# A new opening for a graph-and-experts kernel, and its 127-row transfers cut in two

**Profile.** How to read it: one execution, slowest core, us unless ns; L and a number is a source line. 1 busy time by engine, 2 the same in 40 slices (tenths; PEclk the granted TensorE clock), 3 DMA queues, 4 the chain that set the end, 5 groups by cost and what they waited for, 6 DMA issues and landing times. The chain is left out here.

```text
span 494.4 us, 12031 instructions
## 1 busy us (share of the span) xinstructions
PE 423.0 (86%) x2640; PEld 281.8 (57%) x2640; DVE 452.0 (91%) x3171; ACT 342.2 (69%) x557; POOL 282.1 (57%) x592
## 2 busy tenths in 40 slices
PE   0558999999999999999999999999999999995221
PEld 0338666656665667556665667656666666662100
DVE  5457889999999999999999999999999999999960
ACT  1654666877888778877888778777788779652440
POOL 3570323457656665667566665667656666556460
PEclk9969999999999999999999999999999999997855
DMA  8948704442244423453254423542245410000000
GB/s 276 330 177 300 275 23 162 161 160 83 89 172 172 132 66 143 170 161 97 81 170 170 136 72 132 170 170 95 85 160 170 161 41 20 14 11 12 11 11 21
DMA packets 20207, 62.53 MB, mean 126 GB/s; under 512 B 2209, under 2 KB 16596, under 8 KB 16596
## 3 DMA queue, kind: packets, MB, share of 16 engines
q1 hardware_dynamic: 20180, 62.24, 36.7%
HBM read 55.42 MB, written 3.41 MB: 119 GB/s over the span
## 5 line engine op out<-in xcount | busy, mean ns | idle before, releaser
L945 PE MATMUL agg_ps<-hi,mask 128*128 128x257 f16 x676 | 154.4, 275 | 9.4 <-DVE mask L659 9.4
L944 PE MATMUL agg_ps<-lo,mask 128*128 128x256 f16 x650 | 147.3, 275 | 3.0 <-DVE lo L682 2.9
L547 ACT ACTIVATE sim_sb<-sim_ps,wsim_scale 128x512 f32<-128x512 f32 x104 | 71.1, 684 | 56.6 <-PE sim_ps L986 53.9
L761 DVE MATCH_REPLACE8 rest<-s,sim_sb 128x128 f32<-128x128 f32 x416 | 110.0, 275 | 0.0
L756 DVE MAX8 s<-sim_sb 128x8 f32<-128x128 f32 x416 | 89.5, 277 | 0.8 <-ACT sim_sb L547 0.7
L986 PE MATMUL sim_ps<-wsim_hi,x2t_hi 128*128 128x512 f16 x208 | 80.2, 385 | 11.2 <-POOL x2t_lo L417 9.6
L766 DVE MAX8 s<-rest 128x8 f32<-128x128 f32 x416 | 89.5, 277 | 0.0
L986 PE MATMUL sim_ps<-wsim_lo,x2t_hi 128*128 128x512 f16 x208 | 79.8, 384 | 0.0
L986 PE MATMUL sim_ps<-wsim_hi,x2t_lo 128*128 128x512 f16 x208 | 79.6, 383 | 0.0
L945 PEld LDWEIGHTS agg_ps<-hi,mask 128*128 128x128 f16 x676 | 68.3, 101 | 18.2 <-issue 9.9
L944 PEld LDWEIGHTS agg_ps<-lo,mask 128*128 128x128 f16 x650 | 64.2, 99 | 11.3 <-issue 3.7
(11 more groups left out here) (115 smaller groups left out, 765.5 us busy)
## 6 DMA issues: line engine op xcount, KB each, us to landing
raw<-in_adj_t SPq DMA_DIRECT2D x26, 1664.0 KB, 7.1
xs_cur<-xs SPq DMA_DIRECT2D x26, 128.0 KB, 6.9
x_cur<-in_x SPq DMA_DIRECT2D x25, 128.0 KB, 6.6
out_x<-out_sb SPq DMA_DIRECT2D x25, 128.0 KB, 5.9
xs<-in_x SPq DMA_DIRECT2D x3, 768.0 KB, 6.3
x<-in_wq_t SPq DMA_DIRECT2D x1, 2048.0 KB, 13.4
x<-in_keys_t SPq DMA_DIRECT2D x1, 1024.0 KB, 16.9
xs<-in_x SPq DMA_DIRECT2D x1, 896.0 KB, 7.1
```

The lines of the kernel that those rows point to most:

```text
L547: act.activation(sim_sb[:, b, 4 * g:4 * g + 4], sim_ps[g % 2][:], ACT.Copy, scale=wsim_scale[:, 2:3]).then_inc(sim_ready, 1)
L761: done[k] = signal(dve.match_replace(rest[:, k], best[k][:, 0:8], sim_sb[:, b, q], TAKEN), sb_)
L944: pe.matmul(agg_ps[b][:, 0:D], mask[:, b, c], lo[:, c], start=False, stop=False)
L945: mm = pe.matmul(agg_ps[b][:, 0:D + 1], mask[:, b, c], hi[:, c, 0:D + 1], start=(c == 0), stop=(c == T - 1))
```

**Starting point.**

| | before |
|---|---|
| time, median of 3 | 496.51 us |
| span of the profiled execution | 494.4 us |
| VectorE (DVE) busy | 452.0 us, 91% |
| TensorE (PE) busy | 423.0 us, 86% |
| ScalarE (ACT) busy | 342.2 us, 69% |
| GpSimd (POOL) busy | 282.1 us, 57% |
| VectorE busy from 120 to 400 us | 279.09 of 280 us |

**Reference program.**

```python
mask = (adj > 0)
deg = sum(mask, axis=1)
agg = mask @ x_hat / max(deg, 1)                      # x_hat = layernorm(x)
x1 = x + relu(concat([x_hat @ W_self + b_self, agg @ W_nb + b_nb]) @ W_comb + b_comb)

y = layernorm(x1)
q = y @ W_q                                           # 2 x 8 heads x 128
sim = einsum("pbnhd,hkpd->pbnhk", q, keys)            # 16 rows of 128 keys for each row of x
sx, sy = top_16(sim[0]), top_16(sim[1])
scores, pk_idx = top_16(sx[:, None] + sy[None, :])    # of the 256 sums of each head
h = gelu(einsum("bnd,bnhkd->bnhk", y, down_embed[pk_idx])) * softmax(scores)
out = x1 + einsum("bnhk,bnhkd->bnd", h, up_embed[pk_idx])
```

**Modification.** x is loaded in groups of 4, 6, 6, 6 and 4 tiles; the first four of them are issued ahead of the small weights. ScalarE normalises groups 0 to 2 and VectorE groups 3 and 4. The first adjacency tile comes in two pieces, and W_q and the keys in quarters. Each quarter of the folded key matrix stays in PSUM, in the banks of the similarities, the aggregates or the output; VectorE takes its largest absolute value there, TensorE spreads it over the partitions, each quarter has a scale of its own, and both fp16 halves are read straight out of PSUM. The self part of tile 0 is turned and multiplied ahead of its aggregation, and that aggregation does the high halves of a group before the low ones. The work of tiles 0 to 2 that used to be the loop's first step (i = -1) is written out, and the loop begins at i = 0 on TensorE, ScalarE and VectorE. On ScalarE the masks of tiles 2 and 3 stand in that written order; on VectorE the statistics of tile 1 stand behind the whole ranking of tile 0 (before: behind its second quarter). Every transfer of the last tile's 127 rows (x, its copy for the residual, the output) is issued as 112 and 15 rows.

```diff
 
-    GROUPS = [(T * g // 4, T * (g + 1) // 4) for g in range(4)]
+    GROUPS = [(0, 4), (4, 10), (10, 16), (16, 22), (22, T)]
+    ON_ACT, ON_DVE = (0, 1, 2), (3, 4)
+    CH = 13
+    EVEN = LAST // 16 * 16
+    LAST_PARTS = [(0, EVEN), (EVEN, LAST)]
...
-
-        h_ps, wt_ps = tp2_ps[:, D:D + S], up_ps[0:S, D:D + P]
+        agg_ps = [agg_banks[:, b] for b in range(2)]
+        sim_ps = [sim_banks[:, b].rearrange("p (a k) -> p a k", k=KEYS) for b in range(2)]
+        ob_ps, up_ps = out_banks[:, 0, 0:D], out_banks[:, 1]
...
+                    for r0, r1_ in LAST_PARTS:
+                        sp.dma_start(xs[r0:r1_, T - 1, :],
+                                     x[(T - 1) * P + r0:(T - 1) * P + r1_, :]).then_inc(x_in[g], 16)
...
+            def load_first_raw():
+                sp.dma_start(raw[:, 0, 0:CH], adj_t[0][:, 0:CH]).then_inc(raw_first, 16)
+                sp.dma_start(raw[:, 0, CH:T], adj_t[0][:, CH:T]).then_inc(raw_loaded[0], 16)
+
+            def load_quarter(g):
+                sp.dma_start(wq_in[:, QUARTERS[g]], wq_t[:, QUARTERS[g]]).then_inc(fold_in[g], 16)
+                sp.dma_start(keys_in[:, QUARTERS[g]], keys_t[:, QUARTERS[g]]).then_inc(fold_in[g], 16)
...
+                if type(t) is int and t == T - 1:
+                    for r0, r1_ in LAST_PARTS:
+                        sp.dma_start(out[t * P + r0:t * P + r1_, :], out_sb[r0:r1_, b]).then_inc(stored[b], 16)
+                else:
+                    sp.dma_start(out[bass.ds(t * P, P), :], out_sb[:, b]).then_inc(stored[b], 16)
...
             load_x(0)
             load_x(1)
-            load_small()
             load_x(2)
             load_x(3)
-            load_raw(0, 0)
-            sp.dma_start(wq_in, wq_t).then_inc(fold_in, 16)
-            sp.dma_start(keys_in, keys_t).then_inc(fold_in, 16)
+            load_small()
+            load_x(4)
+            load_first_raw()
+            load_quarter(0)
+            sp.wait_ge(filled, 6)
             load_cur(0, 0)
+            load_quarter(1)
             load_raw(1, 1)
+            load_quarter(2)
+            load_quarter(3)
+            load_cur(1, 1)
             sp.dma_start(down_sb[:], down_t.rearrange("(c p) s -> p c s", p=P)).then_inc(expert_in, 16)
             sp.dma_start(up_sb[:], up).then_inc(expert_in, 16)
             spread_bias()
+            for ready in xs_ready:
+                sp.wait_ge(ready, 1)
             tiles_loop(sp, -3, T + 2, (-3, 5), step)
...
             rstd_of_x(0)
             rstd_of_x(1)
-            low_of_x(0)
             rstd_of_x(2)
+            low_of_x(1)
             rstd_of_x(3)
+            rstd_of_x(4)
             low_of_x(2)
-            residual(0, 0)
+            split_bias()
             rstd_of(0)
-            low_of_x2t(0)
-            pool.wait_ge(mask_rest, 3)
+            mask_part(1, 1)
+            mask_part(2, 0)
             tiles_loop(pool, -1, T + 1, (-2, 4), step)
...
             def high_of_wsim(g):
 
-                if g == 0:
-                    act.wait_ge(scale_step, 2)
-                act.activation(wsim_hi[:, :, g * 512:(g + 1) * 512], wsim[:, :, g * 512:(g + 1) * 512], ACT.Copy,
-                               scale=wsim_scale[:, 1:2]).then_inc(hi_split, 1)
+                act.wait_ge(scale_step, 2 * g + 2)
+                act.activation(wsim_hi[:, :, g * 512:(g + 1) * 512], fold_ps[g][:], ACT.Copy,
+                               scale=wsim_scale[:, g, 1:2]).then_inc(hi_split, 1)
...
@@ -620,30 +667,40 @@
                 if live(4):
                     mask_of(i + 4, b)
 
-            high_of_x(0)
-            normalise_x(1)
-            high_of_x(1)
+            for g in ON_ACT:
+                normalise_x(g)
+                high_of_x(g)
             keep_wab()
-            high_of_x(2)
-            normalise_x(3)
-            high_of_x(3)
+            keep_cvec()
+            for g in ON_DVE:
+                high_of_x(g)
+            keep_self()
             mean(0, 0)
-            keep_wsim(0)
-            keep_wsim(1)
-            keep_lhs(0)
-            keep_wsim(2)
-            keep_wsim(3)
+            keep_neighbours()
             relu(0)
-            for n in range(4, PH // 2):
-                keep_wsim(n)
+            high_of_wsim(0)
             normalise(0)
-            for g in range(4):
-                high_of_wsim(g)
-                if g == 0:
-                    keep_x2t(0)
-                if g == 3:
-                    mean(1, 1)
-            tiles_loop(act, -1, T + 1, (-2, 4), step)
+            keep_x2t(0)
+            high_of_wsim(1)
+            keep_sim(0, 0, 0)
+            high_of_wsim(2)
+            keep_sim(0, 0, 1)
+            mask_inv(2, 0, 0)
+            keep_sim(0, 0, 2)
+            high_of_wsim(3)
+            mask_inv(2, 0, 1)
+            mean(1, 1)
+            keep_lhs(1)
+            keep_sim(0, 0, 3)
+            relu(1)
+            mask_of(2, 0)
+            keep_h(0, 0)
+            normalise(1)
+            keep_x2t(1)
+            mask_inv(3, 1, 0)
+            mask_inv(3, 1, 1)
+            mask_of(3, 1)
+            tiles_loop(act, 0, T + 1, (-2, 4), step)
 
 
...
+            def largest(g):
+
+                dve.wait_ge(wsim_folded, g + 1)
+                dve.tensor_reduce(quarter_max[:, g:g + 1], fold_ps[g][:].rearrange("p k n -> p (k n)"), AX.X, ALU.max,
+                                  apply_absolute_value=True).then_inc(max_ready, 1)
+
+            def scale_wsim(g):
+
+                dve.wait_ge(max_spread, g + 1)
+                dve.tensor_reduce(all_max[:, g:g + 1], spread_ps, AX.X, ALU.max).then_inc(scale_step, 1)
+                dve.wait_ge(scale_step, 2 * g + 1)
+                dve.tensor_scalar(wsim_scale[:, g, 0:1], all_max[:, g:g + 1], TINY, 2.0 ** -15, ALU.max,
+                                  ALU.mult).then_inc(scale_set, 1)
+                dve.wait_ge(scale_set, g + 1)
+                dve.reciprocal(wsim_scale[:, g, 1:2], wsim_scale[:, g, 0:1]).then_inc(scale_step, 1)
+                dve.tensor_scalar(wsim_scale[:, g, 2:3], wsim_scale[:, g, 0:1], 1.0 / UP, None,
+                                  ALU.mult).then_inc(scale_ready, 1)
 
             def low_of_wsim(g):
 
-                dve.wait_ge(scale_step, 3)
+                dve.wait_ge(scale_step, 2 * g + 2)
                 dve.wait_ge(hi_split, g + 1)
-                dve.scalar_tensor_tensor(out=wsim_lo[:, :, g * 512:(g + 1) * 512],
-                                         in0=wsim[:, :, g * 512:(g + 1) * 512], scalar=wsim_scale[:, 1:2],
-                                         in1=wsim_hi[:, :, g * 512:(g + 1) * 512], op0=ALU.mult,
-                                         op1=ALU.subtract).then_inc(lo_split, 1)
+                dve.scalar_tensor_tensor(out=wsim_lo[:, :, g * 512:(g + 1) * 512], in0=fold_ps[g][:],
+                                         scalar=wsim_scale[:, g, 1:2], in1=wsim_hi[:, :, g * 512:(g + 1) * 512],
+                                         op0=ALU.mult, op1=ALU.subtract).then_inc(lo_split, 1)
+
+            def first_residual():
+                dve.wait_ge(r1_ready, 1)
+                dve.wait_ge(x_loaded[0], 16)
+                dve.tensor_tensor(x1[:, 0], r1[:], x_cur[:, 0], ALU.add).then_inc(x1_ready, 1)
+
+            def first_low_of_x2t():
+                dve.wait_ge(x2hi_ready, 1)
+                dve.wait_ge(x2t_ready, 1)
+                dve.tensor_tensor(x2t_lo[:], x2t[:], x2t_hi[:], ALU.subtract).then_inc(x2lo_ready, 1)
...
                 elif live(1):
                     rank(i + 1, 1 - b, b, 3)
 
-            count_neighbours(0, 0)
-            one_over_count(0, 0)
-            for n in range(4):
-                largest(n)
-            mask_whole(1, 1)
-            largest(4)
-            stats(0)
-            mean_and_variance(0)
-            for n in range(5, PH // 2):
-                largest(n)
-            scale_wsim()
-            mask_whole(2, 0)
-            for g in range(4):
-                low_of_wsim(g)
-                if g == 1:
-                    count_neighbours(1, 1)
-                    one_over_count(1, 1)
-
-            tiles_loop(dve, -1, T, (-1, 3), step)
+            def opening():
+
+                for g in range(4):
+                    stats_of_x(g)
+                low_of_x(0)
+                stats_of_x(4)
+                normalise_x(3)
+                mask_first(0)
+                normalise_x(4)
+                mask_first(1)
+                low_of_x(3)
+                low_of_x(4)
+                count_neighbours(0, 0)
+                one_over_count(0, 0)
+                largest(0)
+                first_residual()
+                stats(0)
+                mean_and_variance(0)
+                scale_wsim(0)
+                largest(1)
+                scale_wsim(1)
+                low_of_wsim(0)
+                first_low_of_x2t()
+                mask_second()
+                low_of_wsim(1)
+                largest(2)
+                scale_wsim(2)
```

(211 more changed lines are left out.)

148 lines of the change are left out of this document (64 added, 84 removed).

**Predicted.** The prediction took VectorE as all but saturated from 75 us on, so only the start's shift and the tail counted: 496.5 - 5 (tail) + 2 (later start of tile 1's ranking) = 493.5 us, range 488 to 498.5 us.

**Effect.** Run time went up by 2.5%.

The changed kernel takes 509.62 us (median of 4 runs, 508.87 to 510.39); the kernel before takes 496.44 us in the runs compared with it (496.27 to 496.64, 4 runs). The ratio is 1.0247, with a 95% interval of 1.0219 to 1.0276: 13 us slower, outside the forecast range of 488 to 498.5 us and on the other side. The profiled execution has a span of 507.6 us, against 494.4 us.

A forecast was written before the change was run, and what follows sets the result against it.

The forecast's parts named there:

- The opening: Work before tile 1's ranking: tile 0 aggregated 9 us earlier, yet tile 1's ranking starting 2 us later than before.
- the tail: After the last output is ready: store wait of 7.0 us falls to about 2.2 us, 5 us gained; called the safe term.
- I estimate 31 us: Opening: with the new order tile 0 is aggregated at 31 us instead of 40.33 us, 9 us gained.
- The stretch from that aggregate to tile 1's first rank: From tile 0's aggregate to tile 1's ranking: estimated 46 us, against 34.8 us in the kernel before.
- the forecast 77: Start of tile 1's ranking on VectorE: near 77 us, 2 us later than before.
- The shift: Move of the start of tile 1's ranking, 2 us later; with the tail's gain it was taken as the change's effect.
- the change leaves that part alone: VectorE from 75 us on: all but saturated, idle only a few microseconds afterwards, and claimed untouched by the change.
- The strongest way to the other side: Serial chain behind tile 0's ranking and TensorE at half clock add some 8 us instead of 2: 499.5 us; slower 0.23.

The follow-up runs named there:

- all three reorderings: Changed kernel with the self part's copy, tile 1's count and mean, and ScalarE's masks of tiles 2 and 3 all early: 496.71 us, ratio 0.9987 to the kernel before.

**Why the prediction was wrong.**

**The opening was forecast to cost 2 us and cost 15.1 us at the first rank of tile 1, and 18.5 us in all.** This is the main cause of the outcome: in the new fixed orders VectorE waits in front of the aggregate of tile 0 (6.48 us), of tile 0's last rank (5.11 us) and of tile 1's first rank (11.34 us), while its work until then is the same (50.05 us before, 49.76 us after). With the three waits attacked by reordering alone, all the rest of the new opening kept, the kernel took 496.71 us instead of 509.62, a ratio to the kernel before of 0.9987 (0.9968 to 1.0005). Three misses make up the error: the aggregate of tile 0 came 7.75 us later than forecast, the stretch from it to tile 1's first rank was 5.5 us longer, and another 3.4 us were lost behind that rank. That is 16.7 us, and the time lies 16.1 us above the 493.5 forecast; the tail gave 0.3 us more than forecast.

**The step that failed first: "I estimate 31 us" for the aggregate of tile 0, 9 us earlier than before.** It came at 38.75 us, 1.6 us earlier. The forecast gave no waits for this estimate, and it overlooked one order: TensorE's self part of tile 0 stands ahead of the aggregation, and ScalarE's copy for it stands behind the high halves of the last two groups of x. TensorE idled 6.43 us for it. With only that copy moved ahead of them, the aggregate came at 33.27 us, and the kernel took 505.09 us. In that run TensorE waits another 1.71 us in the middle of the aggregation for the second part of the mask, which VectorE makes behind its normalising of the last four tiles of x (4.14 us); that is most of the 2.3 us still missing, but no run moved it. The clock is a part of the miss in the changed kernel alone: TensorE's granted clock was 0.50 from 29 to 31.3 us and 0.79 during the aggregation, against 1.00 with the copy early.

**The stretch from that aggregate to tile 1's first rank, forecast at 46 us, took 51.5 us (34.8 us before).** The forecast saw the mechanism: VectorE has nothing to do between tile 1's statistics and its first rank, and ScalarE's masks stand ahead of the eviction. It mis-sized the term. Tile 1's count, placed behind the third rank of tile 0, also held back tile 0's last similarities: with the count and mean early, the wait of 5.11 us vanished, the stretch took 43.7 us, tile 1's rank began at 82.65 us and the kernel took 502.81 us. With the masks alone early the rank began at 85.39 us and the profiled span was 4.3 us shorter; its median of 506.84 us does not stand clear of the changed kernel's by the ratios. With all three reorderings the rank began at 76.65 us, next to the forecast 77.

**The shift was taken for the whole effect; "the change leaves that part alone" was not true.** Behind the first rank of tile 1 another 3.4 us were lost, 1.23 + 1.89 us of them ahead of its second rank and of tile 2's statistics. Tile 2's aggregation ends at 89.9 us instead of 73.0, and the new order counts tile 2 behind tile 1's first rank, with ScalarE's eviction of tile 1's second similarities behind the mean that needs this count. With all three reorderings the loss is still there: 411.5 us from that rank to VectorE's last product, against 408.0 before. That the order of the count causes it is read from the trace; no run moved it.

**The tail was right.** The cut of the 127-row store was forecast to give 5 us and gave 5.3 us from the last product to the end (11.3 to 6.0 us). Put alone into the kernel before, it gave 492.61 us, a ratio of 0.9903 (0.9878 to 0.9928), and the queue's last wait fell from 7.0 to 1.1 us. The Trainium skill, in "DMA: Bandwidth & Descriptors", section "Why a DMA increments its semaphore by 16 and not by 1", says that a DMA uses the largest number of engines up to 16 that divides the outer dimension of both sides, and names one engine for 127 partitions; by this rule 112 rows run on 16. The traces agree. The 127-row store of the kernel before moved 23 to 25 GB/s from 489 to 493 us, with 0.07 of the 16 engines busy, as in this stretch (the last two columns are DMA share and GB/s):

```profile
490.00:491.00 1.00, 0.00 (x0) 0.00 (x0) 0.00 (x0) 0.00 (x0) 0.00 (x0) 0.50 0.07 25
```

The 112-row part landed in 1.7 us.

**The strongest way to the other side was named, too cheaply.** It was the serial chain behind tile 0's ranking with TensorE at half clock, adding 8 us, priced at 499.5 us. The chain did it, and TensorE's granted clock was 0.58 from 69.9 to 76.4 us and 0.50 from 79.2 to 82.0 us, but an order problem ahead of the aggregate and the loss behind tile 1's first rank came on top.

**Still open:** with the three waits attacked, the profiled span is 3.9 us longer than that of the kernel before with the cut store (494.2 against 490.3 us). The first rank of tile 1 is even in the two (76.65 against 76.50 us), so the difference lies behind it. Ahead of it VectorE still waits 8.05 us between tile 1's statistics and its first rank. Moving those statistics and the combination ahead of tile 0's last rank brought the rank to 74.75 us and gave back only 0.4 us of span (493.8 us): the output bank holds the fourth key quarter until 60.9 us, and the waits behind the rank grew from 3.1 to 4.3 us. Whether this opening can beat the old one at all was not shown. Rows of single executions also scatter: with an unchanged opening, tile 1's first rank came at 75.14 us in one kernel and at 76.50 us in another.

**What to carry to other kernels.**

When engines run fixed orders, a forecast from "when is the data there" gives the earliest time only: for each wait that ends a stage, look at what stands ahead of the producer on its own engine, above all small copies behind instructions that wait for a third engine. Bringing the first tile's work forward gained nothing here, since the second tile's chain did not come forward with it: tile 0's ranking began 8 us earlier and tile 1's 15 us later. Try the one independent part of a big change by itself: the two-part store was worth 1% alone and was hidden by the rest.

**What the runs showed of the hardware.**

- TensorE's clock after an idle stretch. In the changed kernel TensorE was idle for 6.66 us, until 69.9 us, and the next 6.5 us ran at a mean granted clock of 0.58, a mix of the levels 0.5 (1.2 GHz) and 1 (2.4 GHz), by the windows view (window, its length, busy time of PE, PEld, DVE, ACT, POOL; then TensorE's granted clock, DMA share, GB/s):

```profile
64.00:69.90 5.90, 0.00 (x0) 0.00 (x0) 4.11 (x20) 2.74 (x3) 0.05 (x1) 0.88 0.00 0
69.90:76.40 6.50, 6.49 (x20) 3.87 (x21) 1.95 (x13) 1.27 (x2) 0.00 (x0) 0.58 0.00 0
```

  Tile 0's last six similarity matmuls started 0.43 us apart there, against 0.22 us for those from 48.84 us on. This wait was thus paid for a second time, in the work that followed it. Not every wait was: 2.17 us of idle TensorE ahead of 52.47 us left the granted clock at 1.00 from 52.4 to 54.0 us.

- VectorE and GpSimd at the same time. VectorE normalised six tiles of x in 2.03 us, and then four tiles in 4.14 us, while GpSimd subtracted the high halves of a group:

```profile
20.89 2.03 DVE L738 TENSOR_SCALAR xs<-xs,mv,rs 128x256 f32<-128x256 f32 x6 [3.20 <-POOL rs L354]
...
23.93 4.14 DVE L738 TENSOR_SCALAR xs<-xs,mv,rs 128x256 f32<-128x256 f32 x4
```

```profile
24.47 3.05 POOL L364 TENSOR_TENSOR lo<-xs,hi 128x1536 f16<-128x1536 f32 x1
```

  At 0.34 us a tile the four would have taken 1.4 us. The longest of these instructions took 3.09 us, against 0.41 us for the median one, and GpSimd's took 3.05 us. The Trainium skill, in "SBUF — State Buffer", section "SBUF: two separate sides", says that these two engines share a pair of ports by an exclusive lock, held for a whole instruction. The trace agrees with that, but no run here took the two apart.
